# Scores for the softmax maxima in 512-column units, with one mixed unit for the rest

**Trace summary.** The page is one execution under the profiler, slowest core; times in us unless marked ns, Lnnn a source line. Parts: engine busy times, 40 slices in busy tenths (PEclk is TensorE's granted clock), DMA queues, the critical chain, the costliest instruction groups (busy, mean ns, idle before and its releaser), DMA issues.

```text
span 209.8 us, 4853 instructions; the slowest of 8 cores (208.7 to 209.8 us)
## 1 busy us (share of the span) xinstructions
PE 202.4 (97%) x1869; PEld 161.0 (77%) x1869; DVE 165.8 (79%) x332; ACT 150.2 (72%) x313; POOL 38.0 (18%) x58
## 2 busy tenths in 40 slices
PE   8799998999999999999999999999999999999994
PEld 8798886554454544444468999998999999999993
DVE  2496899789999899984956898886898788978552
ACT  2473425788889899898833988985888888888550
POOL 8126980000000441508002004100000000000000
PEclk9999999999999999999999999999999999999999
DMA  5873275749910005001400066666256566000001
GB/s 128 263 250 117 108 312 216 314 150 252 331 75 3 0 3 175 27 3 41 162 0 3 2 202 203 202 183 187 58 178 217 189 200 200 0 3 0 0 3 50
DMA packets 7079, 26.27 MB, mean 125 GB/s; under 512 B 1384, under 2 KB 3312, under 8 KB 5008
## 3 DMA queue, kind: packets, MB, share of 16 engines
q1 hardware_dynamic: 7056, 25.96, 37.8%
HBM read 19.98 MB, written 0.26 MB: 97 GB/s over the span
## 4 chain that ended last, share of the span: by engine, by line
PE 85%; ACT 5%; DVE 4%; DMA 3%; issue 1%; SPq 1%; DVEq 0%
PE psum L1338 22%; PE psum L1358 22%; PE psum L1244 13%; PE psum L1058 9%; PE psum L1120 8%; PE psum L1231 7%; ACT prob L611 3%; DMA wk_raw<-in_wk 3%; DVE mx L758 1%; PE psum L1135 1%; ACT o_sb L601 1%; PE psum L1188 1%; PE psum L1150 1%; DVE divided L821 1%; PE psum L1388 1%
## 5 line engine op out<-in xcount | busy, mean ns | idle before, releaser
L758 DVE TENSOR_REDUCE mx<-psum 128x2 f32<-128x800 f32 (+2 forms) x64 | 61.4, 989 | 7.2 <-PE psum L1120 6.7
L611 ACT ACTIVATE prob<-psum 128x512 f32<-128x512 f32 (+1 forms) x112 | 57.3, 570 | 10.1 <-PE psum L1231 7.7
L885 DVE TENSOR_TENSOR w_lo<-w_raw,w_hi 128x512 fp32r<-128x512 f32 x56 | 38.4, 686 | 12.1 <-ACT w_hi L595 12.0
L595 ACT ACTIVATE w_hi<-w_raw 128x512 fp32r<-128x512 f32 x64 | 40.4, 631 | 0.0
L1358 PE MATMUL psum<-w_hi,h_hi 128*128 128x256 f32 x128 | 36.1, 282 | 0.0
L1358 PE MATMUL psum<-w_hi,h_lo 128*128 128x256 f32 x128 | 35.9, 281 | 0.0
L1358 PE MATMUL psum<-w_lo,h_hi 128*128 128x256 f32 x128 | 35.8, 280 | 0.0
L1244 PE MATMUL psum<-prob,v_sb 128*17 128x256 f32 (+1 forms) x416 | 35.1, 385 | 0.5
L1338 PE MATMUL psum<-xT_hi,w_hi 128*128 128x256 f32 x128 | 33.2, 282 | 0.1
L656 ACT ACTIVATE r_sb<-psum,cols_c 128x256 f32<-128x256 f32 x64 | 30.3, 474 | 4.1 <-PE psum L1338 2.9
L1338 PE MATMUL psum<-xT_hi,w_lo 128*128 128x256 f32 x128 | 32.9, 280 | 0.0
(11 more groups left out here) (175 smaller groups left out, 271.2 us busy)
## 6 DMA issues: line engine op xcount, KB each, us to landing
w_raw<-in_W SPq DMA_DIRECT2D x16, 1024.0 KB, 6.0
k_st<-kp_hi SPq DMA_DIRECT2D x14, 200.2 KB, 2.2
k_st<-kp_lo SPq DMA_DIRECT2D x7, 200.2 KB, 2.3
ctx_raw<-in_ctxT SPq DMA_DIRECT2D x2, 400.0 KB, 8.6
q_st<-qp_hi SPq DMA_DIRECT2D x4, 128.0 KB, 2.1
ctx_raw<-in_ctxT SPq DMA_DIRECT2D x1, 402.0 KB, 6.1
ctx_raw<-in_ctxT SPq DMA_DIRECT2D x1, 399.0 KB, 9.7
k_st<-kp_hi SPq DMA_DIRECT2D x6, 50.0 KB, 1.8
```

Source lines behind the costliest of these rows:

```text
L595: eng.activation(dst, raw, ACT.Copy).then_inc(S_("we_hi"), 1)
L611: eng.activation(prob[gs % PR][0:r, 0:len(tiles), h, :], score_bank(gs, h)[0:r, 0:S * len(tiles)] .rearrange("p (n s) -> p n s", s=S), ACT ...
L758: eng.tensor_reduce(mx2[:, g % 2, st, :, c], slot_of(item).rearrange("p (h t) -> p h t", h=HG)[:, :, 0:real_width(c)], AX.X, ALU.max).then ...
L885: eng.tensor_tensor(dst, raw, hi.bitcast(fp32), ALU.subtract).then_inc(S_("we_lo"), 1)
```

**Old kernel.**

- time, median of 3 runs: 211.84 us (211.74, 211.84, 234.17)
- the profiled execution, its own time: 211.67 us
- its span on the slowest core: 209.8 us (cores 208.7 to 209.8)
- granted TensorE clock by core: 0.997 to 1.0
- busy: TensorE matmul, VectorE, ScalarE: 202.4, 165.8, 150.2 us
- VectorE's reductions of the scores: 64, 61.4 us in all
- TensorE's matmuls into them: 128, 25.8 us busy

**Reference program.**

```python
def attention(q, k, v, ...):                       # 16 heads of 16 columns
    qh = split_heads(q @ wq + bq)                  # q: layernorm(x), 512 rows per batch element
    kh = split_heads(k @ wk + bk)                  # k = v = context, 1601 rows
    vh = split_heads(v @ wv + bv)
    scores = einsum('bhsk,bhtk->bhst', qh, kh) / sqrt(16)
    attn = softmax(scores, axis=-1)
    return merge_heads(einsum('bhst,bhtk->bhsk', attn, vh)) @ wo + bo

x = x + tanh(g_xattn) * attention(layernorm(x), ctx, ctx, ...)
x = x + tanh(g_ffn) * ffn(layernorm(x), ...)       # 8 experts of 1024, gates by entmax
```

**Change tried.** The first pair of heads keeps its eight units. From the second on, the key axis (1602 columns, one of them padding) is cut into three chunks of 512 and a rest of 66. The full chunks give six units of two 512-column matmuls. The rests of both token tiles share a seventh unit of four 66-column matmuls, laid side by side in each head's half of the slot and read by one reduction. `ITEM_PLAN` holds one item less, and the turn moves from the sixth step to the fifth.

```diff
+        WIDE = 512
+        NWIDE = -(-TW // WIDE)
+        REST = TW - (NWIDE - 1) * WIDE
+
+        def orders(g):
+            if g == 0:
+                return [(st, c) for c in range(NCH) for st in range(ST)]
+            return [(st, c) for c in range(NWIDE - 1) for st in range(ST)] + [(None, NWIDE - 1)]
+
+        def last_unit(g):
+            return len(orders(g)) - 1
...
-        ITEM_PLAN = ((0, 1), (0, 1), (1, 0), (1, 1), (0, 1), (0, 1), (1, 1))
+        ITEM_PLAN = ((0, 1), (0, 1), (1, 1), (0, 1), (0, 1), (0, 1), (0, 1))
...
-                    eng.tensor_reduce(mx2[:, g % 2, st, :, c],
-                                      slot_of(item).rearrange("p (h t) -> p h t", h=HG)[:, :, 0:real_width(c)],
-                                      AX.X, ALU.max).then_inc(S_("slot_read"), 1)
-                    if u == UNITS - 1:
+                    scores_of = slot_of(item).rearrange("p (h t) -> p h t", h=HG)
+                    if g == 0:
+                        made, maxima = scores_of[:, :, 0:real_width(c)], mx2[:, 0, st, :, c]
+                    elif st is not None:
+                        made, maxima = scores_of, mx2[:, g % 2, st, :, c]
+                    else:
+                        made = scores_of[:, :, 0:ST * REST].rearrange("p h (i t) -> p h i t", i=ST)\
+                            [:, :, :, 0:T - WIDE * c]
+                        maxima = mx2[:, g % 2, :, :, c].rearrange("p i h -> p h i")
+                    eng.tensor_reduce(maxima, made, AX.X, ALU.max).then_inc(S_("slot_read"), 1)
+                    if u == last_unit(g):
...
-                    for h in range(HG):
-                        rows = slice(HR_ * h, HR_ * h + HR_)
-                        last = eng.matmul(slot_of(item)[:, 512 * h:512 * h + width(c)],
-                                          q_st[rows, g, 128 * st:128 * st + 128], k_st[rows, g, chunk(c)],
-                                          start=True, stop=True)
+                    keys = chunk(c) if g == 0 else slice(WIDE * c, min(WIDE * c + WIDE, TW))
+                    w = keys.stop - keys.start
+                    for i, tokens in enumerate(range(ST) if st is None else (st,)):
+                        for h in range(HG):
+                            rows = slice(HR_ * h, HR_ * h + HR_)
+                            last = eng.matmul(slot_of(item)[:, 512 * h + w * i:512 * h + w * i + w],
+                                              q_st[rows, g, 128 * tokens:128 * tokens + 128], k_st[rows, g, keys],
+                                              start=True, stop=True, skip_group_check=st is None)
```

More of the change, by code:

```diff
@@ L210, in ring_bank @@
             return bank[4 + job_at[job] % RING]
-        UNITS = ST * NCH
+        WIDE = 512
[7 more added lines that the diff above has]
+            return len(orders(g)) - 1
         LEAD, TURN_AFTER = 4, 2
         def units(g, first, end):
-            order = [(st, c) for c in range(NCH) for st in range(ST)]
-            return [("unit", g, *u, i) for i, u in enumerate(order)][first:end] if g < NG else []
+            return [("unit", g, *u, i) for i, u in enumerate(orders(g))][first:end] if g < NG else []
         def with_turn(g, more):
             return more + units(g + 1, 0, TURN_AFTER) + [("turn", g)] + units(g + 1, TURN_AFTER, LEAD)
-        PRO = with_turn(0, units(0, 0, UNITS))
-        ITEM_PLAN = ((0, 1), (0, 1), (1, 0), (1, 1), (0, 1), (0, 1), (1, 1))
+        PRO = with_turn(0, units(0, 0, last_unit(0) + 1))
+        ITEM_PLAN = ((0, 1), (0, 1), (1, 1), (0, 1), (0, 1), (0, 1), (0, 1))
         FOLD_AT = (1, 3)
@@ L233, in group_items @@
         def group_items(g):
-            queue = units(g + 1, LEAD, UNITS) + (units(g + 2, 0, TURN_AFTER) or [None] * TURN_AFTER) \
+            queue = units(g + 1, LEAD, last_unit(g + 1) + 1) + (units(g + 2, 0, TURN_AFTER) or [None] * TURN_AFTER) \
                 + [("turn", g + 1)] + units(g + 2, TURN_AFTER, LEAD) if g + 1 < NG else []
@@ L766, in maximum @@
                         eng.tensor_reduce(mx[:, :, :], mx2[:, g % 2, :, :, :], AX.X, ALU.max).then_inc(S_("mx_made"), 1)
-                    if g == 0 and u == UNITS - 1:
+                    if g == 0 and u == last_unit(g):
                         eng.wait_ge(S_("mx_made"), 1)
```

**Forecast.** TensorE was taken to pace the 8.87 us period per pair of heads, its items summing to 8.8 us. New units cost 2.31 us against 2.28, nothing to within 0.1 us, seven times: 212.0 us, range 210.7 to 213.7.

**Outcome.** New time over old: 1.0224, so slower.

The changed kernel takes 216.55 us (median of 4 executions, 216.47 at the fastest) where the kernel before takes 211.85 us: 4.7 us more, ratio 1.0224 with a 95% interval of 1.0201 to 1.0247. Now and then an execution has one die at a lower clock; the comparisons here are of the others.

A forecast was written before the change was run, and what follows sets the result against it.

The forecast's parts named there:

- still read in time: VectorE reading the two slots: a 1.23 us reduction against a step of about 1.2 us, with two short items between.
- The turn comes one step earlier, which nothing waits for: Order of items in each pair's period: moving the turn one step earlier delays nothing; no cost was put on it.
- TensorE's term: Units for the maxima on TensorE's queue: 6 x 0.33 + 0.33 = 2.31 us against 2.28, nothing to within 0.1 us.
- The forecast's own way to a slower end: TensorE's units: columns not hidden, narrow matmuls 0.185 us each, 3.0 us, 216.8 us total; slower by over 2%: chance 0.06.
- VectorE's serial sum: VectorE's reductions per pair of heads: 6 x 1.23 + 0.43 = 7.8 us after, against 7.9; off the path.
- TensorE's queue fills most of a period: TensorE's queue per pair of heads: units, scores, value matmuls and turn sum to 8.8 us, the whole period.
- that chain TensorE's without a hole: While heads are worked through, the chain of waits runs over TensorE without a real hole, repeating every 8.87 us.

**Why the prediction was wrong.**

The forecast was 212.0 us, range 210.7 to 213.7, no change, and the kernel took 216.55 us, 4.7 more than before.

**The main cause is VectorE's longer reduction behind two slots.** The forecast said that slots are "still read in time", because a reduction of 1.23 us stands against a step of about 1.2 us. That compared two rates. What a slot needs is a round trip: the two 512-column matmuls until they have landed, the reduction of 1.22 us, the handover, and the tail of the reduction ahead. It was measured at 1.92 us from one unit's start to the next start in the same slot, while the items between, in the step with two of them, take 1.54. TensorE lost 0.38 us there in every period, and VectorE stood idle 1.0 us in the same period, behind the turn: 7.8 us of work in a period of 9.5 still made the others wait. With nothing changed but the reductions, which read 400 of the 512 columns and so leave scores out of the maxima, the round trip was 1.68 us and the kernel took 213.81 us (ratio 1.0101): 2.6 of the 4.7 us came back, by ScalarE's copies of the output about three fifths of it in the start and the rest in the repeated periods.

The Trainium skill has the rule on the page Perfetto Trace Analysis, in Optimizing Scalar/DVE Operations: if ScalarE or VectorE isn't saturated but causes bubbles on other engines, breaking its instructions up may let work end sooner. The traces agree from the other side: the change merged reductions on an engine that idled already, saved 0.1 us of its time per pair of heads and made a bubble of 0.38 us.

**The start was left out of the forecast.** It priced the repeated period only. Around 31 to 34 us, where the second pair's first units stand between the first pair's maxima and their turn, VectorE's work is the path itself: TensorE waited 0.64 and 0.63 us for it (0.53 and 0.40 before) and was busy 1.73 us of three instead of 2.06. On five cores the granted clock then fell from 1.00 to 0.50 (1.2 GHz) for about 3 us. With the second pair left at 400 columns no core's clock fell, the first copy of the output came at 47.1 us instead of 48.5, and the kernel took 214.85 us: 1.6 us of the loss. This overlaps with the main cause, since shorter reductions alone cured the start too (first copy at 46.6 us). Most of it is the clock: from the final maximum of the first pair to that of the second passed 10.6 us on the five cores whose clock fell and 9.2 on the three whose clock held, 1.4 us less.

The Trainium skill's page TensorE: Matmul & The Clock Gate says under What's actually happening that the gate has two states, 1.2 and 2.4 GHz, and that recent activity of TensorE sets it. The runs agree: levels 0.50 and 1.00, and the fall behind the emptier stretch. Three cores with the same 1.7 us of work kept the full clock, and in the other executions it was other cores whose mean clock was low, so neither the work in that stretch nor the core alone decides it.

**"The turn comes one step earlier, which nothing waits for" was wrong.** The plan that brings the turn forward has two items in the third step and one less in the last, so TensorE comes early to scores that need ScalarE, once ScalarE also splits the experts' weights: there a wide unit and the scores behind it took 0.46 and 0.43 us of queue instead of 0.34 and 0.32, some 0.2 us a period. With matmuls and reductions both cut to 400 columns this loss stayed (0.51 us for a unit that takes 0.29 elsewhere), so it belongs to the order and not to the width. With the turn put back in the sixth step and the two crowded items apart, the period fell from 9.48 to 9.18 us and the kernel to 215.02 us; that removed the slot wait, and moved the wait for ScalarE rather than ending it.

**TensorE's term was right in size by itself and too small in its setting.** Forecast were 0.33 us for a 512-column pair and 0.33 for the narrow four, 2.31 us a period. Measured were 0.34 with scores behind it, 0.36 for the narrow four, and 2.48 in sum against 2.38 before; in the kernel with the turn back in the sixth step, 0.43 for a pair between the turn's short scores and the value matmuls. With the wide units' matmuls cut to 400 columns as well as the reductions, the kernel took 212.25 us (ratio 1.0004, 0.9979 to 1.0029), and its last output copy came 1.0 us earlier than with the reductions cut alone. The forecast's own way to a slower end, 216.8 us with no column hidden and narrow matmuls at 0.185 us each, came near the measured time by a mechanism that is not there: it asked for 3.0 us of units a period.

Together these close the later periods, of 9.48 us against 8.87: 0.23 us went with the shorter reductions (9.25), 0.17 more with the narrower matmuls (9.08), and the 0.21 left are the order's wait for ScalarE. In the early period, without that wait, the same steps go from 9.26 over 9.03 to 8.76, with 8.81 before. The terms are not independent: the better order alone also removed the wait for the slot.

What held: VectorE's serial sum hardly changes (7.8 us), and TensorE's queue fills most of a period before. But not all of it: once a period the chain of waits before goes through ScalarE for 1.4 us (its exponentials and the copy of the output), and a 400-column unit there took 0.43 us instead of 0.28. The forecast called that chain TensorE's without a hole, and so did not ask what a new order does to ScalarE's deadlines.

Left open: with the better order 0.31 us per later period remain (9.18 against 8.87), and 0.22 in the early one (9.03 against 8.81), where ScalarE splits no weights; how much of that 0.22 is the width and how much the new neighbours of the units, no run parts.

**What to carry to other kernels.**

With two buffers, check the round trip and not the rate: make, hand over, the reader's tail, read, hand back, against the time that the items between the two uses take, at the most crowded place of the order. A unit made 28% wider asks for a new order as well, and one item less in a plan moves every neighbour's wait; find the steps with two items and the steps with none. Price the prologue apart: there the same longer unit can be the path, and a stretch in which TensorE works 0.3 us less can cost it its clock.

**What was not expected of the hardware.**

- Five of eight cores fell to half clock behind a stretch in which TensorE worked 1.72 to 1.73 us of three, and two of eight in the kernel with the turn put back; in the profiled executions with 2.06 us or more there, none did. The fall cost 1.4 us. It is not fixed to a core or a kernel: in three executions of the changed kernel five, three and four cores had a mean clock of 0.992, not the same ones, and in one of eleven of the kernel before on another chip one core had it too (213.76 us, where most took 211.5 to 212.5).
- What a group of matmuls costs in TensorE's queue depends on its neighbours: four 256-column scores take 0.43 us alone between value matmuls, which is their 1024 columns at 2.4 GHz, and mostly 0.27 to 0.36 behind a unit; a 512-column pair takes 0.34 in front of scores and 0.43 in front of values. I read this as matmuls on the two halves of the rows overlapping each other, until the switch to the value matmuls ends it; no run tried that by itself.
